# Scatter-adds of a mixture-of-experts tile loop in two chains, with a second sum buffer in DRAM

## The chip, the cores and the metric

The program runs on the 8 cores of one Trainium2 chip, every core with its own rows of the output and no traffic between cores. The metric is the device time of the slowest core in microseconds (us). A change under about 0.5% can't be told from none in this kernel.

## The reference, cut to what matters

One transformer layer on an input of 2 x 8192 x 1024 in fp32. First causal attention over layer-normed rows, added to x. Then a feed-forward part, whose result is what the change moves about:

```python
shape = x.shape
xt = x.reshape(-1, DIM)                    # layer-normed rows, DIM 1024
weights, indices = _gate(xt, gate_w)       # 4 of 16 experts for each row
c = c.at[jnp.arange(T)[:, None], indices].add(weights)
h1 = jnp.einsum('td,edi->tei', xt, w1)
h3 = jnp.einsum('td,edi->tei', xt, w3)
a = jax.nn.silu(h1) * h3
y = jnp.einsum('tei,eid,te->td', a, w2, c)
z = jax.nn.silu(xt @ ws1) * (xt @ ws3) @ ws2   # the shared expert
return (y + z).reshape(shape)
```

and the layer's result is x + y + z. Each core has 2048 rows (16 slots of 128), so 8192 pairs of row and expert.

## The kernel before

**Attention, about the first 800 us.** TensorE walks over 72 jobs (a panel of keys by a slot of 128 own rows); as each slot is finished, SyncE stores x + attention of the slot to `out` in DRAM (`s.dma_start(out_d[n], acc(n))`) and its normed rows in bf16 to `xr_d`.

**Shared expert and routing.** The shared expert's up part is 32 units (`shared_up(k)`, 4 groups of 512 rows, 8 units of 16 matmuls of 512 columns each), its down part 16 units (`shared_down(tt)`, 16 matmuls each, into the one PSUM tile `PB`). ScalarE takes a down unit's result to SBUF (`z_evac`, buffers `ZB` and `ZL`), GpSimd adds it to `out` with an accumulating DMA. Units 0 to 15 of the up part and 0 to 7 of the down part come ahead of the expert tiles (`NG_EARLY = 2` groups); the others are laid between the expert tiles by two tables, `SUP_AT` and `SDN_AT`, one up unit every second tile in two stretches, one down unit every fourth. Between the early units TensorE also ranks the rows and builds the token lists (`ranks`, `token_list(0..3)`).

**Expert tiles.** The pairs are sorted by expert and cut in 79 tiles of 128 rows (`NTILE`). Tile i takes: a gather of its rows from `xr_d` into `XIN` (`rows(i)`, `NXIN = 4` buffers), transposes (`rows_turn`), 64 matmuls up (`up(i)`, L1384), 8 matmuls down (`down(i)`, L1401), two evacuations scaled by the gate into `YS[i % 4]` (VectorE the first half, L1018, ScalarE the second, L1220), and a scatter-add of the 128 rows to `out` (`add_tile(i)`, L634). Weights come by `weights13` (L605) and `weights2` (L613) into four buffers each; where the expert has not changed in its buffer, the index is out of bounds and the DMA moves nothing, but it is issued. Two tiles can hold the same row, so a scatter-add starts only when the one before it has landed: the list `CHAIN` holds the 79 tiles and the 8 late shared results in one order, and `add_out` counts their landings.

**GpSimd's order** is written by hand. In pass i of its loop it issues `rows(i + 4)`, waits for the chain and issues `add_tile(i - 2)`, then a late shared result if one is due, then `weights13(i + 4)` (which waits for `up(i)`) and `weights2(i + 3)` (which waits for `down(i - 1)`). What stands behind a wait for the chain waits too. All these DMAs go through GpSimd's one queue (q0).

```python
w.wait_ge(add_out, 16 * CHAIN_AT[("tile", i)])
g.indirect_dma_start(out_rows, bass.IndirectOffsetOnAxis(ap=SIDX[:, i:i + 1], axis=0),
                     ys(i)[:, :], None, bounds_check=last_row, oob_is_err=False,
                     compute_op=ALU.add).then_inc(add_out, 16)
```

TensorE's order of the tile loop is `up(i)`, `down(i - 1)`, `rows_turn(i + 2)`, then what `late(i)` says.

Of the kernel before, what the change touches and what calls it, by code (L numbers as in the profile page):

```python
# [14 lines left out]
D = 1024  # L15
# [18 lines left out]
NXIN = 4  # L34
# [54 lines left out]
NG_EARLY = 2  # L89
# [22 lines left out]
ROUTE = {6: [("rank", 0)], 13: [("list", 0)], 15: [("list", 1)]}  # L112


SUP_AT = {8 * g + b: 4 + 36 * (g - NG_EARLY) + 2 * b for g in range(NG_EARLY, 4) for b in range(8)}
SDN_AT = {4 * g + r: 22 + 36 * (g - NG_EARLY) + 4 * r for g in range(NG_EARLY, 4) for r in range(4)}


def late(i):
    return [("sup", k) for k in SUP_AT if SUP_AT[k] == i] + [("sdown", t) for t in SDN_AT if SDN_AT[t] == i]  # L120

CHAIN = []
for _i in range(NTILE + 2):
    if _i >= 2:
        CHAIN.append(("tile", _i - 2))
    CHAIN += [("shared", t) for t in SDN_AT if SDN_AT[t] + 1 == _i]
CHAIN_AT = {x: n for n, x in enumerate(CHAIN)}


def tensor_order():
# [15 lines left out]
    for k in range(8 * NG_EARLY):  # L148
        o += ROUTE.get(k, []) + [("sup", k)]
    o += [("sdown", 0), ("list", 2), ("sdown", 1), ("list", 3)]  # L150
    o += [("sdown", t) for t in range(2, 4 * NG_EARLY)]
    o += [("xtp", 0), ("xtp", 1)]
    for i in range(NTILE + 1):
# [6 lines left out]
        o += late(i)  # L160
    return o


PE = tensor_order()
# [7 lines left out]
NS_UP = 32  # L172
# [32 lines left out]
def build_program():  # L205
# [15 lines left out]
    out_rows = out_d.rearrange("s p d -> (s p) d")  # L221

    with contextlib.ExitStack() as stk:
# [8 lines left out]
        def ps(name, shape, dt):  # L232
# [50 lines left out]
               at("APRL", A_Q, 4096, BF16)]  # L283
        ZB = [at(f"ZB{i}", A_Q + 4 * KB * i, D, F32) for i in range(4)] + [
            at(f"ZB{i + 4}", A_ACC + 16 * KB + 4 * KB * i, D, F32) for i in range(2)]
        ZL = [at(f"ZL{i}", A_Q + 16 * KB + 4 * KB * i, D, F32) for i in range(2)]
# [4 lines left out]
            at(f"YS{i + 2}", A_Q + 8 * KB + 4 * KB * i, D, F32) for i in range(2)]  # L291
        AT = at("AT", A_STG + 8 * KB, 1024, BF16)
        XIN = [at(f"XIN{i}", A_LANE + 4 * XW * i, XW, F32) for i in range(3)] + [at("XIN3", o + 1280, XW, F32)]
# [118 lines left out]
        z_out = [sem(f"z_out{i}") for i in range(6)]  # L412
# [10 lines left out]
        r_gsc, gsc_out, add_out = sem("r_gsc"), sem("gsc_out"), sem("add_out")  # L423
# [65 lines left out]
        def sil_s(k):  # L489
            n = S_AT[("sup", k)] % 2  # L490
            return (SILE if k < 8 * NG_EARLY else SIL)[:, n * 512:(n + 1) * 512]
# [11 lines left out]
        def ys(i):  # L503
            return YS[i % 4]
# [59 lines left out]
        def gpsimd(g):  # L564
# [92 lines left out]
            for i in range(NXIN):  # L657
                rows(i)
# [926 lines left out]
```

## Time and profile before

| what | value |
|---|---|
| median of 3 runs | 1658.43 us (1652.58 to 1658.64) |
| the profiled execution | 1655.52 us, span of its slowest core (core 6) 1653.9 us |
| spans of the 8 cores | 1637.4 to 1653.9 us |
| TensorE busy | 1374.7 us, 83% of the span |
| GpSimd busy | 418.7 us, 25% |
| GpSimd's DMA queue q0 | 53.7% of the 16 engines' span |

A span runs from the first to the last instruction of a core. PE is TensorE, DVE VectorE, ACT ScalarE, POOL GpSimd, SP SyncE; a "DMA share" is the mean busy share of the core's 16 DMA engines, and "DMA GB/s" what they moved. Instructions are counted busy without their waits.

### The profile page before, as it was taken

Reading aid. Unit: us, or ns where it says so; the run is one execution under the profiler, and the core shown is the slowest. Engines: PE = TensorE matmul, PEld = TensorE weight load, DVE = VectorE, ACT = ScalarE, POOL = GpSimd, SP = SyncE. Lnnn points to the kernel's source line nnn. Section 1 sums busy time; section 2 is a strip of 40 time slices with the busy share of each in tenths; the row PEclk is TensorE's granted clock in tenths of the full one; section 3 lists DMA queues with packets and bytes.
Section 4 is the critical chain, followed back from the end, with each engine's and each line's share of the span. In section 5 each row is a group of like instructions: output and inputs, shape, how many; then the busy total and the mean of one; then the engine's idle time right before and its main releaser. Section 6 shows DMA issues by size and latency. Waiting matters only on the chain.

```text
span 1653.9 us, 31753 instructions; the slowest of 8 cores (1637.4 to 1653.9 us)
## 1 busy us (share of the span) xinstructions
PE 1374.7 (83%) x11669; PEld 857.6 (52%) x11840; DVE 626.8 (38%) x1238; ACT 669.0 (40%) x1058; POOL 418.7 (25%) x393
## 2 busy tenths in 40 slices
PE   2799999999999898886796499887587889896782
PEld 1344454555455444443442377665466667675571
DVE  4544337465655667563671022221111122221110
ACT  3665446546656576653211133232222223232220
POOL 1000000000000000000023255554455554655442
PEclk9899999999999999997899799999888999998975
DMA  7444576557647575574126998797877777757864
GB/s 171 138 110 111 115 141 138 131 115 154 134 94 158 139 166 136 145 147 121 62 102 103 229 217 154 132 228 178 163 127 139 159 153 158 161 88 154 190 108 64
DMA packets 70601, 232.83 MB, mean 141 GB/s; under 512 B 27632, under 2 KB 28144, under 8 KB 60848
## 3 DMA queue, kind: packets, MB, share of 16 engines
q0 software_dynamic: 49664, 167.46, 53.7%
q1 hardware_dynamic: 20784, 63.32, 11.3%
q8 instruction: 97, 1.59, 0.4%
q14 instruction: 56, 0.46, 0.1%
HBM read 491.89 MB, written 96.08 MB: 356 GB/s over the span
## 4 chain that ended last, share of the span: by engine, by line
DMA 41%; PE 40%; issue 8%; DVE 5%; ACT 3%; POOL 1%; POOLq 0%; DVEq 0%; SPq 0%; ACTq 0%
DMA out<-YS,SIDX 29%; PE S L1269 13%; PE PB L1285 10%; PE S L1325 4%; PE T L1239 4%; PE S L1297 3%; DMA out<-ZL 3%; PE S L1251 2%; DMA out<-ZB 2%; DMA STG<-x_seq 2%; DMA XIN<-xr_d,TOKI 1%; DMA STG<-x_own 1%; PE S L1384 1%; DMA out<-ACC 1%; DVE SM L757 1%
## 5 line engine op out<-in xcount | busy, mean ns | idle before, releaser
L1384 PE MATMUL S<-XT,W 128*128 128x128 bf16 x5056 | 313.6, 226 | 6.2 <-DMA W<-wb,WIX 5.2
L1384 PEld LDWEIGHTS S<-XT,W 128*128 128x128 bf16 x5056 | 305.3, 102 | 12.5 <-issue 6.8
L1269 PE MATMUL S<-K,Q 128*128 128x512 bf16 x1073 | 251.6, 386 | 12.5 <-DVE ACC L797 7.3
L1285 PE MATMUL PB<-V,PTS 128*128 128x512 bf16 x1035 | 242.8, 383 | 3.1 <-issue 0.4
L1011 DVE TENSOR_TENSOR AT<-SIL,S 128x512 bf16<-128x512 f32 x79 | 54.3, 687 | 500.4 <-PE S L1384 500.4
L634 POOL DMA_INDIRECT out<-YS,SIDX x79 | 127.2, 1610 | 214.9 <-DMA out<-YS,SIDX 167.2
L1269 PEld LDWEIGHTS S<-K,Q 128*128 128x128 bf16 x1088 | 106.0, 99 | 139.8 <-issue 23.7
L562 POOL DMA_DIRECT2D wb<-w_img x32 | 16.6, 519 | 625.3 <-PE S L1269 625.3
L1285 PEld LDWEIGHTS PB<-V,PTS 128*128 128x128 bf16 x1088 | 104.3, 99 | 114.4 <-issue 5.0
L1220 ACT ACTIVATE YS<-PB,CK 128x512 f32<-128x512 f32 x79 | 54.3, 687 | 247.6 <-DVE CKD L1004 138.1
L1104 ACT COPY PTS<-T 128x1024 bf16<-128x1024 bf16 (+1 forms) x72 | 69.4, 963 | 201.8 <-PE T L1239 201.7
L1401 PE MATMUL PB<-W,AT 128*128 128x512 bf16 x554 | 134.9, 384 | 4.3
L1239 PE MATMUL T<-IDB,XIN 128*128 128x128 bf16 x632 | 54.4, 236 | 100.4 <-DMA XIN<-xr_d,TOKI 100.4
L1204 ACT COPY XT<-T 128x1024 bf16<-128x1024 bf16 x79 | 79.5, 1007 | 104.4 <-PE T L1239 104.3
L1325 PE MATMUL S<-XF,SHW 128*128 128x512 bf16 x506 | 119.4, 394 | 0.5 <-issue 0.2
L757 DVE TENSOR_REDUCE SM<-S 128x1 f32<-128x1024 f32 (+1 forms) x56 | 64.8, 1157 | 128.7 <-PE S L1269 128.7
L1239 PEld LDWEIGHTS T<-IDB,XIN 128*128 128x128 bf16 x632 | 45.0, 106 | 124.9 <-issue 113.4
L605 POOL DMA_INDIRECT W<-wb,WIX x79 | 84.3, 1067 | 33.0 <-issue 18.8
L1212 ACT ACTIVATE SIL<-S 128x512 f32<-128x512 f32 x79 | 47.2, 597 | 108.8 <-PE S L1384 108.8
L1401 PEld LDWEIGHTS PB<-W,AT 128*128 128x128 bf16 x632 | 59.0, 99 | 58.1 <-issue 7.1
L783 DVE SCALAR_TENSOR_TENSOR ACC<-ACC,SM,PB 128x1024 f32<-128x1024 f32 x56 | 71.6, 1278 | 45.7 <-PE PB L1285 45.6
L613 POOL DMA_INDIRECT W<-w_img,WIX x79 | 79.5, 1006 | 24.6 <-issue 23.3
(151 smaller groups left out, 1634.4 us busy)
## 6 DMA issues: line engine op xcount, KB each, us to landing
STG<-x_seq SPq DMA_DIRECT2D x64, 512.0 KB, 5.6
wb<-w_img POOLq DMA_DIRECT2D x32, 1024.0 KB, 10.8
STG<-x_own SPq DMA_DIRECT2D x16, 512.0 KB, 5.3
ACC<-x_own SPq DMA_DIRECT2D x16, 512.0 KB, 6.8
out<-ACC SPq DMA_DIRECT2D x16, 512.0 KB, 6.1
xr_d<-HI SPq DMA_DIRECT2D x16, 256.0 KB, 3.4
SHW<-w_img POOLq DMA_DIRECT2D x2, 2048.0 KB, 22.6
out<-ZB POOLq DMA_DIRECT2D x8, 512.0 KB, 39.2
```

The costliest lines, as they stand in the source:

```text
L605: g.indirect_dma_start(W13[wi(i)][:, :], None, wb13, bass.IndirectOffsetOnAxis(ap=WIX[:, i:i + 1], axis=0), bounds_check=last, oob_is_err= ...
L613: g.indirect_dma_start(W2[wi(i)][:, :], None, w2_img[0:NW, :], bass.IndirectOffsetOnAxis(ap=WIX[:, i:i + 1], axis=0), bounds_check=last, o ...
L634: g.indirect_dma_start(out_rows, bass.IndirectOffsetOnAxis(ap=SIDX[:, i:i + 1], axis=0), ys(i)[:, :], None, bounds_check=last_row, oob_is_ ...
L757: v.reduce_max(smc(C_NRM + j % 2), src, axis=AX.X, negate=True).then_inc(mx_done, 1)
L783: v.scalar_tensor_tensor(acc(m), acc(m), smc(C_ALPHA + j % 3), PB[:, :], ALU.mult, ALU.add).then_inc(ac_done, 1)
L1204: s.copy(two(XT, i, D), tb(("xtp", i))[:, :]).then_inc(x_ev, 1)
L1239: i = t.transpose(tb(x)[:, c * 128:(c + 1) * 128], src[:, c * 128:(c + 1) * 128], IDB[:, :])
L1269: i = t.matmul(sbuf_s(x)[:, bank * 512:(bank + 1) * 512], own_q(Q, m, d), K[:, d * 1024 + bank * 512:d * 1024 + (bank + 1) * 512], start=( ...
L1285: i = t.matmul(PB[:, h * 512:(h + 1) * 512], PTS[:, lo:lo + 128], V[:, kt * D + h * 512:kt * D + (h + 1) * 512], start=(kt == 0), stop=(kt ...
L1325: i = t.matmul(sbuf_s(x)[:, part * 512:(part + 1) * 512], SHW13[half][:, lo:lo + 128], XF[:, g * 4096 + d * 512:g * 4096 + (d + 1) * 512], ...
L1384: ins = t.matmul(sbuf_s(x)[:, part * 512 + c * 128:part * 512 + (c + 1) * 128], W13[wi(i)][:, lo:lo + 128], two(XT, i, D)[:, d * 128:(d + ...
L1401: ins = t.matmul(PB[:, h * 512:(h + 1) * 512], two(AT, i, 512)[:, c * 128:(c + 1) * 128], W2[wi(i)][:, lo:lo + 512], start=(c == 0), stop= ...
```

## The change

The sum is held in two DRAM buffers: `out` and a new `out2`. All 32 up units and 16 down units of the shared expert now run ahead of the expert tiles; SyncE stores their results to `out2` with plain stores (no adding). Even tiles are scatter-added to `out`, odd ones to `out2`, each with a chain of its own. When both chains have ended, 16 accumulating DMAs from DRAM to DRAM add `out2` to `out`, 512 KB each. The gather gets 7 buffers in place of 4; `YS` stays at 4 buffers.

```diff
-NXIN = 4
+NXIN = 7
+NYS = 4
...
-NG_EARLY = 2
...
-    for k in range(8 * NG_EARLY):
+    for k in range(NS_UP):
         o += ROUTE.get(k, []) + [("sup", k)]
-    o += [("sdown", 0), ("list", 2), ("sdown", 1), ("list", 3)]
-    o += [("sdown", t) for t in range(2, 4 * NG_EARLY)]
+    o += [("sdown", t) for t in range(NSLOT)]
...
-        o += late(i)
...
-    out_rows = out_d.rearrange("s p d -> (s p) d")
+    out2 = nc.dram_tensor("out2", [NSLOT, 128, D], F32).ap()
+    sums = [out_d, out2]
+    sum_rows = [x.rearrange("s p d -> (s p) d") for x in sums]
...
-        ZB = [at(f"ZB{i}", A_Q + 4 * KB * i, D, F32) for i in range(4)] + [
-            at(f"ZB{i + 4}", A_ACC + 16 * KB + 4 * KB * i, D, F32) for i in range(2)]
-        ZL = [at(f"ZL{i}", A_Q + 16 * KB + 4 * KB * i, D, F32) for i in range(2)]
+        ZB = [at(f"ZB{i}", A_Q + 16 * KB + 4 * KB * i, D, F32) for i in range(4)]
...
+        def ys_free(w, i):
+            if i >= NYS:
+                w.wait_ge(add_out[i % 2], 16 * ((i - NYS) // 2 + 1))
...
# SyncE
+            for tt in range(NSLOT):
+                w.wait_ge(z_ev, 2 * tt + 2)
+                s.dma_start(out2[tt], z_buf(tt)[:, :]).then_inc(z_out[tt % 4], 16)
...
# GpSimd
-            def add_early(tt):
-                w.wait_ge(z_ev, 2 * tt + 2)
-                g.dma_start(out_d[tt], z_buf(tt)[:, :], accum_op=ALU.add).then_inc(z_out[tt % 6], 16)
             def add_tile(i):
                 w.wait_ge(y_ev0, i + 1)
                 w.wait_ge(y_ev1, i + 1)
-                w.wait_ge(add_out, 16 * CHAIN_AT[("tile", i)])
-                g.indirect_dma_start(out_rows, ...
+                w.wait_ge(add_out[i % 2], 16 * (i // 2))
+                g.indirect_dma_start(sum_rows[i % 2], ...
-                                     compute_op=ALU.add).then_inc(add_out, 16)
-            def add_late(tt):
-                w.wait_ge(z_ev, 2 * tt + 2)
-                w.wait_ge(add_out, 16 * CHAIN_AT[("shared", tt)])
-                g.dma_start(out_d[tt], z_buf(tt)[:, :], accum_op=ALU.add).then_inc(add_out, 16)
+                                     compute_op=ALU.add).then_inc(add_out[i % 2], 16)
...
+            w.wait_ge(s_y, 16)
+            weights13(2)
+            weights13(3)
+            w.wait_ge(s_y, 2 * NSLOT)
+            wait_z(w, NSLOT - 1)
+            for i in range(4, NXIN):
+                rows(i)
...
-                for tt in SDN_AT:
-                    if SDN_AT[tt] + 1 == i:
-                        add_late(tt)
...
-            w.wait_ge(add_out, 16 * len(CHAIN))
+            for c in range(2):
+                w.wait_ge(add_out[c], 16 * ((NTILE + 1 - c) // 2))
+            for tt in range(NSLOT):
+                g.dma_start(out_d[tt], out2[tt], accum_op=ALU.add, max_dma_last_dim=4096).then_inc(sum_out, 16)
+            w.wait_ge(sum_out, 16 * NSLOT)
```

## Rows read from the trace of the kernel before

**Rows 1.** The page: TensorE's busy time and the 40 slices.
```profile
PE 1374.7 (83%) x11669; PEld 857.6 (52%) x11840; DVE 626.8 (38%) x1238; ACT 669.0 (40%) x1058; POOL 418.7 (25%) x393
...
PE   2799999999999898886796499887587889896782
...
DMA  7444576557647575574126998797877777757864
```

**Rows 2.** The page: the chain that ended last, by line.
```profile
DMA out<-YS,SIDX 29%; PE S L1269 13%; PE PB L1285 10%; PE S L1325 4%; PE T L1239 4%; PE S L1297 3%; DMA out<-ZL 3%; PE S L1251 2%; DMA out<-ZB 2%; DMA STG<-x_seq 2%; DMA XIN<-xr_d,TOKI 1%; DMA STG<-x_own 1%; PE S L1384 1%; DMA out<-ACC 1%; DVE SM L757 1%
```

**Rows 3.** Waits from 932 us on: waiter, releaser, us in total, times, longest.
```profile
POOL out L634 <- DMA out<-YS,SIDX: 167.2, 53, 8.8
...
PE T L1239 <- DMA XIN<-xr_d,TOKI: 100.4, 26, 11.3
...
POOL out L641 <- DMA out<-YS,SIDX: 45.0, 7, 8.5
```

**Rows 4.** Instructions that read YS: ns min/median/max, first and last start; landing times.
```profile
L634 POOL DMA_INDIRECT out<-YS,SIDX x79: 1552/1612/1632, 951.9 to 1643.1; - x79
...
DMA to landing us min/median/max: 2.7/6.9/13.6
```

**Rows 5.** Stretches in time: length, busy per engine, TensorE's granted clock, DMA share, DMA GB/s.
```profile
807.00:867.00 60.00, 59.49 (x315) 28.78 (x319) 45.81 (x113) 11.25 (x18) 10.50 (x5) 0.98 0.19 70
888.00:932.00 44.00, 13.94 (x67) 5.96 (x66) 0.00 (x0) 4.31 (x8) 6.63 (x8) 0.69 1.02 150
932.80:1621.40 688.60, 577.96 (x6610) 442.49 (x6688) 135.70 (x329) 193.02 (x267) 357.84 (x311) 0.91 0.76 160
1621.40:1653.90 32.50, 0.29 (x2) 0.00 (x0) 0.75 (x1) 0.69 (x1) 6.21 (x4) 0.54 0.38 60
960.00:1020.00 60.00, 59.58 (x698) 44.76 (x705) 15.69 (x37) 19.88 (x28) 30.78 (x27) 1.00 0.89 186
```

**Rows 6.** The chain of waits, 860 to 950 us: start, us, what.
```profile
863.79 3.45 PE S L1325 x16
867.25 1.73 PE PB L1339 x8
...
876.46 3.41 PE PB L1339 x15
...
880.68 1.90 PE PB L1339 x8
...
888.28 36.34 DMA out<-ZB
...
933.41 14.48 DMA W<-wb,WIX
```

**Rows 7.** Instructions of TensorE in time around the first tile and around tile 55.
```profile
932.87 3.73 PE L1384 MATMUL S<-XT,W 128*128 128x128 bf16 x64 [0.96 <-ACT XT L1204]
...
1451.65 3.74 PE L1384 MATMUL S<-XT,W 128*128 128x128 bf16 x64
...
1457.40 3.74 PE L1384 MATMUL S<-XT,W 128*128 128x128 bf16 x64
```

**Rows 8.** The same in the stretch of lower granted clock before the end.
```profile
1599.80 4.37 PE L1384 MATMUL S<-XT,W 128*128 128x128 bf16 x64
...
1606.62 4.37 PE L1384 MATMUL S<-XT,W 128*128 128x128 bf16 x64
```

**Rows 9.** Instructions of GpSimd in time, one pass of its loop.
```profile
1444.23 1.62 POOL L634 DMA_INDIRECT out<-YS,SIDX  x1 [1.64 <-DMA out<-YS,SIDX]
...
1450.09 1.62 POOL L634 DMA_INDIRECT out<-YS,SIDX  x1 [0.30 <-issue]
```

**Rows 10.** The chain of waits at the end.
```profile
1635.83 6.56 DMA out<-YS,SIDX
...
1643.15 1.55 POOL out L634
```

**Rows 11.** Stretches that hold accumulating DMAs alone (columns as in rows 5).
```profile
1628.00:1650.00 22.00, 0.00 (x0) 0.00 (x0) 0.00 (x0) 0.00 (x0) 4.66 (x3) 0.50 0.47 72
...
921.00:936.00 15.00, 9.06 (x89) 5.93 (x90) 0.00 (x0) 4.68 (x7) 2.81 (x3) 0.74 1.06 210
```

**Rows 12.** The page: DMA issues, KB each, median us to landing.
```profile
out<-ACC SPq DMA_DIRECT2D x16, 512.0 KB, 6.1
...
out<-ZB POOLq DMA_DIRECT2D x8, 512.0 KB, 39.2
```

More of the change, by code:

```diff
@@ L108, in on_dve @@
     return what in ("glo", "glog")
[L112 to L129, printed above, removed]
+ROUTE = {6: [("rank", 0)], 13: [("list", 0)], 15: [("list", 1)], 17: [("list", 2)], 19: [("list", 3)]}
 def tensor_order():
@@ L171 @@
 T_AT = {x: n for n, x in enumerate(T_USE)}
-NS_UP = 32
 class Once:
@@ L656, in gpsimd @@
             w.wait_ge(gsc_out, 16)
-            for i in range(NXIN):
+            for i in range(4):
                 rows(i)
@@ L982, in vector @@
             ones_a(3)
+            mul(16)
             ones_b(3)
+            mul(17)
             w.wait_ge(l_mm, 4)
@@ L995, in vector @@
             w.wait_ge(r_done, 1)
+            for k in range(19, NS_UP):
+                mul(k)
             for i in range(NTILE + 1):
@@ L1014, in vector @@
                     w.wait_ge(ck_done, i)
-                    wait_z(w, 4 * NG_EARLY - 1)
-                    if i >= 5:
-                        w.wait_ge(add_out, 16 * (CHAIN_AT[("tile", i - 5)] + 1))
+                    wait_z(w, NSLOT - 1)
+                    ys_free(w, i - 1)
                     v.tensor_scalar(ys(i - 1)[:, 0:512], PB[:, 0:512], CK[:, (i - 1) % 4:(i - 1) % 4 + 1], None,
                                     ALU.mult).then_inc(y_ev0, 1)
-                for what, k in late(i):
-                    if what == "sup":
-                        mul(k)
         def scalar(s):
@@ L1193, in scalar @@
             s.activation(EXPS[:, :], LOG[:, :], AF.Exp).then_inc(r_exp, 1)
-            for k in range(8 * NG_EARLY):
+            for k in range(NS_UP):
                 silu(k)
-            for tt in range(4 * NG_EARLY):
+            for tt in range(NSLOT):
                 z_evac(tt)
@@ L1223, in scalar @@
                     xev(i + 2)
-                for what, k in late(i):
-                    if what == "sup":
-                        silu(k)
-                    else:
-                        z_evac(k)
         T_KEY = {k: n + 1 for n, k in enumerate(k for what, k in T_USE if what == "keytp")}
@@ L1489, in tensor @@
                     rows_turn(i + 2)
-                for what, k in late(i):
-                    if what == "sup":
-                        shared_up(k)
-                    else:
-                        shared_down(k)
         with nc.Block() as block:
```

81 lines of the change are left out of this document (30 added, 51 removed).

## The prediction

> **What bounds the kernel now.** I read the page first. TensorE is busy 83% of the span, and the slices show where it is not: they are 9s over most of attention, and from the 23rd slice on (about 910 us) they go down to 4 and seldom reach 9, while the DMA slices are highest there [rows 1]. Next the chain that ended last: 29% of the whole span is one kind of work, the scatter-adds of the tiles, and another 3% the late shared results in the same chain [rows 2]. So the expert stage is a chain of DMAs and not of matmuls. The waits from 932 us on say the same from GpSimd's side: 167.2 us in 53 waits of a scatter-add for the one before it, 45.0 us more for a late shared result behind a scatter-add. TensorE's own wait is 100.4 us in 26 times for gathered rows [rows 3]; I read this as the same cause one step on, since the gather stands behind the chain's wait in GpSimd's order. The stretches give the size: 578.0 of 688.6 us busy from the first tile's matmuls to the last, a DMA share of 0.76, and then 32.5 us with almost no TensorE at all, in which four scatter-adds follow each other [rows 5]. A link of the chain costs (1643.1 - 951.9) / 86 = 8.04 us, from the first to the last scatter-add, with 79 tiles and 8 late results in between [rows 4]; the median landing is 6.9 us of it, the rest is wake-up and issue.
>
> Ahead of the tiles there is a second loss: between 888 and 932 us TensorE is busy 13.9 us of 44, with the DMA engines full (share 1.02) [rows 5]. The chain of waits names it: 36.3 us for a ZB buffer whose accumulating DMA is not through, and right after the first tiles 14.5 us for weights that were asked for late [rows 6].
>
> **Part 1: the whole shared expert ahead of the tiles.** Sixteen up units with the rank and two lists took 60 us (807 to 867) at full TensorE [rows 5]. Sixteen more with the other two lists cost 60 us again at the most: up units end at 927 in place of 867.25. A down unit is 3.4 us of matmul and a short gap for its evacuation; from 876.46 to 880.68 is 4.22 us [rows 6]. I take 4.25. Sixteen of them: 68 us, to 995. This supposes that nobody waits for a ZB buffer. There are four, a buffer is needed again after 17 us, and SyncE's plain store of the same size lands in 6.1 us median, where the accumulating one took 39.2 behind the weight loads in GpSimd's queue [rows 12]. If that cover failed, a wait as before (36 us) would come back; I keep it for the upper end. From the last down unit to the first tile's matmuls 2 us passed (931 to 932.87 [rows 6, 7]), so the tiles start at 997 in place of 933: **+64 us**. The stall on weights (14.5 us) should go: those loads are now asked for after down unit 7, some 30 us before they are needed. It is inside the next term.
>
> Waits that come new: GpSimd waits for all stores of z before `rows(4)` to `rows(6)`; behind it stand `rows(7)` and `weights13(4)`. The last store lands about 6 us after 995, so these go out by about 1005, and tile 4 needs them at 997 + 4 x 5.75 = 1020. Covered. VectorE's list work now has the `mul` of units 16 to 18 between it; it is busy 45.8 of 60 us in that stretch [rows 5], so it keeps up.
>
> **Part 2: the tile stage.** With the chain cut in two, a scatter-add has two tile periods for its 6.9 us plus 1.1 us. What is next?
>
> - TensorE: with nothing to wait for, tile to tile is 1457.40 - 1451.65 = 5.75 us at a granted clock of 1.00 [rows 7], and 6.82 us at the lower one near the end [rows 8]. The late shared work is gone from the stage. 79 x 5.75 = 454 us at the least, 79 x 6.82 = 539 us if the clock stayed low. In the stretch from 960 to 1020, TensorE without idle time, the grant was 1.00 [rows 5]; it falls after idle time, and idle time is what goes. So I stay near the first.
> - GpSimd: it still issues four indirect DMAs for each tile. One unblocked pass, from one scatter-add to the next, is 5.86 us [rows 9]. 79 x 5.86 = 463 us. This is right beside TensorE, and no wait of GpSimd can be made up.
> - The DMA engines: 0.76 x 688.6 = 523 us of work in this stage [rows 5]. The eight late adds leave it. Three scatter-adds alone took 0.47 x 22 = 10.3 us of the engines, 3.4 each; packed behind each other at a share of 1.06 the accumulating DMAs moved 210 GB/s, so 0.524 MB in 2.5 us [rows 11]. So between 523 - 27 = 496 us (nothing gets denser) and 523 - 20 - 79 x 0.9 = 432 us (every scatter-add at the packed rate) are left.
>
> The floor is 463 us by GpSimd, the DMA engines want 432 to 496. From 960 to 1020 the kernel already ran with TensorE full at a DMA share of 0.89 [rows 5], so a share of 0.9 does not stall it, but bursts of weights will. I take 6.2 us for a tile, 79 x 6.2 = 490 us, against 688.6: **-198 us**. Low end 463, high end 553 (7.0 a tile; a share that is held at 0.9 with 496 us of DMA work gives 551).
>
> **Part 3: the end.** Before, 32.5 us passed after the last matmul, since four scatter-adds were still queued [rows 5]. Now at most the last one of each chain: 0.75 us evacuation, 6.6 us to landing [rows 10], a little for a backed-up GpSimd and some 4 us that stand after the last landing in the trace too: 14 us. **-18 us.**
>
> Then comes what was not there: 16 accumulating DMAs of 512 KB, DRAM to DRAM, with nothing beside them. No row shows this form. Below: the packed rate from SBUF, 16 x 2.5 = 40 us [rows 11]. Above: the rate of single ones, 16 x 3.4 = 54 us, and three halves of it for a source that is read from DRAM as well (three streams in place of two): 82 us. They wait for nothing between each other, and issues cost GpSimd about 1 us each, so they are packed; but all eight cores do it at once. I take 3.3 us each and 3 us for the last landing: **+56 us**, ends 43 and 84.
>
> A page speaks against the lower end here. The Trainium skill (HBM Reference, Specifications) gives some 358 GB/s for each core when both cores of a memory domain stream. The pass reads 16.8 MB and writes 8.4 MB, so an estimate by that page is 70 us and the sum would be 14 us higher; no stretch of the trace before shows such a pass.
>
> **Sum.** +64 - 198 - 18 + 56 = -96 us. The profiled execution had a span of 1653.9 us and 1655.5 us in all, 3 us under the median of the runs. 1655.5 - 96 = 1559.5; I say **1560 us**, 5.9% under the median.
>
> **Rivals.**
>
> - *The stage becomes bound by the DMA engines (or memory), and the final pass is dear.* Stage 553 in place of 490, pass 76 in place of 56: 1560 + 63 + 20 = 1643 at the full price of both, 1600 to 1643 for parts of it. For it: shares over 1.0 exist, and TensorE idled in them when it waited for the queue's order [rows 5]. Against it: the average is 0.76.
> - *The two chains do not come apart (slower).* Both go through the same queue and the same 16 engines. If two scatter-adds in flight just landed twice as late, a tile would cost a link as before: 79 x 8.04 = 635 us in place of 490, so 1560 + 145 = 1705 us. It decides from 490 + 98 = 588 us for the stage, 7.4 us a tile, a landing of about 14 us in each chain. Against it: the engines work 3.4 of the 6.6 us of a scatter-add alone [rows 10, 11], half of its landing is latency that can overlap. The Trainium skill says that descriptors of one ring are consumed in ring order (DMA: Bandwidth & Descriptors, Queues, rings and completion order), so a scatter-add lands behind the weight load issued ahead of it; the landings of up to 13.6 us agree [rows 4].
> - *Everything packs well:* stage 463, pass 43: 1560 - 27 - 13 = 1520 us.
> - *The longer front is hidden nowhere* is no rival but certain: TensorE is full there. It is why the gain is not 200 us.
>
> **Numbers.** Forecast, 1530 to 1600: 0.62. DMA-bound and dear, 1600 to 1650: 0.18. Packs well, under 1530: 0.12. Chains stay tied, over 1650: 0.08. The range reaches into both neighbours, 1515 to 1630. Measurement of this kernel tells about 0.5% from no change, so under 1650 is faster: 0.91; 1650 to 1667: 0.02; over: 0.07.
>
> **What would show it.** First L1384 near 997 us; no wait for ZB or for the first weights; TensorE's wait for XIN down from 100 us to under 30; GpSimd's wait for the chains under 40 us; tile to tile about 6.2 us at a DMA share near 0.9; last matmul near 1487; then one stretch of about 56 us with DMA alone. I am wrong if the landing of the scatter-adds grows to 12 us and more, if the share stays at 1.0 with TensorE idle, or if the last pass takes over 80 us.

## The result: 1.8% slower, and the profile after

The changed kernel took 1678.2 to 1696.0 us in four executions, the kernel before on the same chip 1652.6 to 1658.6 in three. The ratio is 1.018, with an interval of 1.011 to 1.026. The forecast was 1560 us and faster. In some executions of any of these kernels, whatever the kernel, a few cores run longer at a lower granted clock (with them the first four of the changed kernel have a median of 1740.0 us); the ratios leave these out, and in the profile after they are cores 0 and 1, so the readings below are of cores 3 and 6.

First the spans of the cores in the profile after.

```profile
core 2: 1660.7 us, clock 0.947
core 3: 1685.2 us, clock 0.941
...
core 5: 1634.9 us, clock 0.937
core 6: 1616.7 us, clock 0.942
```

Before, the eight cores lay within 17 us of each other. Now one half of the chip (cores 4 to 7) ends at 1617 to 1635 us, and of the other half cores 2 and 3 at 1661 and 1685. The metric is the slowest core, so the better half counts for nothing.

The tile stage of core 3 and then of core 6: TensorE's matmuls up (count, ns, first and last start).

```profile
L1350 PE MATMUL S<-XT,W x5056: 216/219/314, 997.7 to 1602.9; 128*128 128x128 bf16 x195
```

```profile
L1350 PE MATMUL S<-XT,W x5056: 216/219/314, 994.5 to 1525.2; 128*128 128x128 bf16 x195
```

Both begin where the prediction had them, at 997 us. From there to the last matmul it is 534 us on core 6 and 609 us on core 3, which answers to the 688.6 us of [rows 5]; 490 were predicted. What TensorE waited for in the stage (waiter, releaser, us, times, longest), core 3:

```profile
PE S L1350 <- issue: 68.9, 115, 1.3
PE PB L1367 <- issue: 20.6, 36, 1.0
...
POOL out L621 <- DMA out<-YS,SIDX: 1.7, 1, 1.7
```

and core 6:

```profile
POOL out L621 <- DMA out<-YS,SIDX: 88.8, 25, 10.0
PE S L1350 <- DMA W<-wb,WIX: 51.0, 21, 7.0
PE PB L1367 <- DMA W<-w_img,WIX: 6.4, 6, 2.1
```

The wait for gathered rows, 100.4 us in [rows 3], is gone on both. So is nearly all of the chain's wait on core 3 (1.7 us in place of 167.2). On core 6, where the DMA engines are busy to 0.95 (below), TensorE waits 57 us for weights. On core 3 it waits for no transfer. Instead TensorE stops 151 times for "issue", 89.5 us in short pauses of 1.3 us at most, which no semaphore of the profile explains. Many of them lie inside the 64 matmuls of a tile, between which the program has no wait at all. The same 400 us of core 3 and of core 6 (columns as in rows 5):

```profile
1010.00:1410.00 400.00, 337.90 (x4076) 255.94 (x4074) 78.47 (x204) 111.30 (x152) 233.45 (x203) 0.94 0.87 187
```

```profile
1010.00:1410.00 400.00, 355.18 (x4708) 297.00 (x4706) 92.23 (x232) 128.88 (x177) 264.95 (x229) 0.96 0.95 199
```

Core 3 is "busy" 338 us and yet gets through some 51 tiles (203 instructions of GpSimd, about four a tile) where core 6 gets through 57. A good part of its loss hides inside busy time. Part of that is the clock: the mean grant is 0.94 here. Over the 609 us of the stage that costs up to 0.06 x 609 = 37 us, an estimate. In time it looks like this on core 3, TensorE and then GpSimd:

```profile
1306.04 3.81 PE L1350 MATMUL S<-XT,W 128*128 128x128 bf16 x64
...
1312.80 2.73 PE L1350 MATMUL S<-XT,W 128*128 128x128 bf16 x46
1316.55 0.44 PE L1350 MATMUL S<-XT,W 128*128 128x128 bf16 x5 [1.03 <-issue]
1318.07 1.54 PE L1350 MATMUL S<-XT,W 128*128 128x128 bf16 x13 [1.08 <-issue]
```

```profile
1314.70 0.98 POOL L613 DMA_INDIRECT XIN<-xr_d,TOKI  x1 [0.27 <-issue]
1315.95 1.61 POOL L621 DMA_INDIRECT out<-YS,SIDX  x1 [0.27 <-issue]
```

One tile's 64 matmuls take 3.81 us. A later one's take 6.8 us, with two pauses inside, while GpSimd issues indirect DMAs back to back; its last 13 matmuls need 0.12 us each in place of 0.06, at a mean grant of 0.51 (half speed) from 1318 to 1320 us. The trace of before has these pauses too, on its core 1, a core that the prediction didn't look at:

```profile
PE T L1239 <- DMA XIN<-xr_d,TOKI: 63.1, 13, 12.9
PE S L1384 <- issue: 26.9, 54, 1.1
```

There they cost next to nothing, as far as the equal spans tell: the chain of scatter-adds held all cores to the same pace, and TensorE would have waited for rows in that time anyway. The core that the prediction read (6) has none.

Last the added pass on core 6, from GpSimd's timeline and its landing times, and then on core 3.

```profile
1541.07 13.59 POOL L667 DMA_DIRECT2D out<-out  x16 [6.17 <-DMA out<-YS,SIDX]
```

```profile
DMA to landing us min/median/max: 5.0/30.8/62.1
```

```profile
L667 POOL DMA_DIRECT2D out<-out x16: 933/3206/5587, 1619.4 to 1627.3; - x16
```

The pass starts 12 to 13 us after the last matmul and ends the span: 1616.7 - 1541.1 = 75.6 us on core 6, 1685.2 - 1619.4 = 65.8 us on core 3.

### The profile page after: what moved, and what is told of

Read it like the earlier page. It is cut to its first block, busy times and chain, and to the rows that moved or that the text cites. A ratio compares the mean times of both kernels' runs of the same rounds, so it can differ in the third digit from the quotient of the medians.

```text
span 1782.0 us, 31933 instructions; the slowest of 8 cores (1616.7 to 1782.0 us)
## 1 busy us (share of the span) xinstructions
PE 1440.6 (81%) x11840; PEld 864.9 (49%) x11840; DVE 625.2 (35%) x1238; ACT 667.6 (37%) x1058; POOL 415.9 (23%) x393
## 2 busy tenths in 40 slices
DMA packets 72904, 238.07 MB, mean 134 GB/s; under 512 B 28144, under 2 KB 28656, under 8 KB 63408
## 4 chain that ended last, share of the span: by engine, by line
PE 72%; issue 12%; DVE 5%; DMA 4%; ACT 3%; POOL 1%; another core or an unknown queue 1%; DVEq 0%; SPq 0%; ACTq 0%; POOLq 0%
PE S L1350 19%; PE S L1235 12%; PE PB L1367 10%; PE PB L1251 9%; PE S L1291 6%; PE T L1205 5%; PE PB L1305 3%; PE S L1263 3%; PE S L1217 3%; DMA out<-ACC 1%; DVE SM L739 1%; DMA STG<-x_own 1%; DMA out<-YS,SIDX 1%; DMA STG<-x_seq 1%; DVE ACC L779 1%
## 5 line engine op out<-in xcount | busy, mean ns | idle before, releaser
L1350 PE MATMUL S<-XT,W 128*128 128x128 bf16 x5056 | 349.0, 225 | 151.5 <-issue 149.8
L1251 PE MATMUL PB<-V,PTS 128*128 128x512 bf16 x1088 | 247.9, 380 | 0.0
L1367 PE MATMUL PB<-W,AT 128*128 128x512 bf16 x632 | 194.5, 464 | 2.2 <-issue 2.0
L1083 ACT COPY PTS<-T 128x1024 bf16<-128x1024 bf16 (+1 forms) x72 | 69.4, 964 | 197.6 <-PE T L1205 197.6
L1291 PE MATMUL S<-XF,SHW 128*128 128x512 bf16 x512 | 114.4, 386 | 3.4 <-DVE APR L804 3.4
L1367 PEld LDWEIGHTS PB<-W,AT 128*128 128x128 bf16 x632 | 68.5, 115 | 91.3 <-issue 54.2
L613 POOL DMA_INDIRECT XIN<-xr_d,TOKI x79 | 77.1, 976 | 63.5 <-DMA out<-ZB 36.7
L1030 ACT ACTIVATE V<-STG,SM 128x1024 bf16<-128x1024 f32 x64 | 79.5, 1243 | 6.2
```

The costliest lines, as they stand in the source:

```text
L1030: s.activation(dst, stg(what, k), AF.Identity, scale=lc(ln, RSTD), bias=lc(ln, NMR)).then_inc(ln_norm, 1)
L1251: i = t.matmul(PB[:, h * 512:(h + 1) * 512], PTS[:, lo:lo + 128], V[:, kt * D + h * 512:kt * D + (h + 1) * 512], start=(kt == 0), stop=(kt ...
L1291: i = t.matmul(sbuf_s(x)[:, part * 512:(part + 1) * 512], SHW13[half][:, lo:lo + 128], XF[:, g * 4096 + d * 512:g * 4096 + (d + 1) * 512], ...
L1350: ins = t.matmul(sbuf_s(x)[:, part * 512 + c * 128:part * 512 + (c + 1) * 128], W13[wi(i)][:, lo:lo + 128], two(XT, i, D)[:, d * 128:(d + ...
L1367: ins = t.matmul(PB[:, h * 512:(h + 1) * 512], two(AT, i, 512)[:, c * 128:(c + 1) * 128], W2[wi(i)][:, lo:lo + 512], start=(c == 0), stop= ...
```

## Experiments

The theory after this reading: the second chain works, but GpSimd's DMA instructions, now with no chain between them, hold TensorE back on the cores of one half. Rivals: the traffic of the weights or of the scatter-adds does it; the instruction stream of TensorE comes too slowly; the data of those cores is unlucky; or the last pass alone makes the kernel slower. Other chips were used than for the first comparison. On some the slower half was cores 4 to 7, on two (that of e13, e14 and e15, and that of e16 and e17) cores 0 to 3; "slow half" is below the half with the pauses. Within it the cores differ too: at four DMA instructions a tile two of the four cores (4 and 6, or core 2 above) take 538 to 585 us for the stage, the other two 595 to 627. The figures below are of the slower two unless it says otherwise.

### Without the last pass

```diff
-            for tt in range(NSLOT):
-                g.dma_start(out_d[tt], out2[tt], accum_op=ALU.add, max_dma_last_dim=4096).then_inc(sum_out, 16)
-            w.wait_ge(sum_out, 16 * NSLOT)
```

> The changed kernel without the last pass: the 16 DMAs that add out2 to out are left out, so the output lacks the odd tiles and the shared expert. Theory A (the expected gain was lost in three places: the last pass costs more than the 56 us I gave it, TensorE on cores 0 to 3 is short of instructions in the tile stage, and the queue of weight loads holds it up on cores 4 to 7) expects the span of every core to fall by the pass and nothing else: 66 to 75 us on each core, fast runs near 1613 us on core 3. Rival B (the pass costs about what I said, all else is in the tile stage): 50 to 58 us, near 1627 us.

Measured: ratio 0.979 (0.974 to 0.984) to the kernel before. Against 1.018 with the pass (on another chip) that is 0.039 x 1660 = 65 us, which agrees with the 65.8 us of core 3. Without it the kernel is only 2.1% faster, although the best half is at 1533 to 1542 us:

```profile
core 3: 1532.7 us, clock 0.962
...
core 5: 1620.5 us, clock 0.958
...
core 7: 1616.5 us, clock 0.959
```

So the pass turns the sign, and the two halves' difference, 80 us, is there without it.

### One chain with all else kept

```diff
-                w.wait_ge(add_out[i % 2], 16 * (i // 2))
-                g.indirect_dma_start(sum_rows[i % 2], ...
+                w.wait_ge(add_out[0], 16 * i)
+                g.indirect_dma_start(sum_rows[0], ...
```

> The changed kernel with all 79 tiles in one chain to out; out2 holds the shared expert alone, and the last pass stays. It tells what the second chain itself is worth. If the chain bounds the stage as before, a tile costs one link of about 8.0 us, the stage 79 x 8.0 = 635 us on all cores, and the whole about 1745 us, with cores 4 to 7 some 110 us longer than with two chains and cores 0 to 3 only 20 to 50 us longer, since their stage is already about 610 us with two chains for another reason. If the second chain gave nothing, all cores stay where they are (1605 to 1694 us).

Measured: ratio 1.059 (1.054 to 1.064), spans 1720 to 1759 us. The stage took 611 to 621 us on the better half (core 3 from 994.9 to 1605.9) and 625 to 650 us on the other. Against the run without the pass, on the same chip, the two chains are worth about 90 us on the better half, but only 13 and 50 us on the two slowest cores (5 and 7). The chain's wait of core 3 is back, and the wait for weights with it:

```profile
POOL out L621 <- DMA out<-YS,SIDX: 189.1, 65, 9.0
PE S L1349 <- DMA W<-wb,WIX: 118.8, 37, 8.7
```

### No traffic of weights

```diff
+            few = g.to_reg(127)
-                                     bounds_check=last, ...
+                                     bounds_check=last if i < 4 else few, ...
```

> The changed kernel with the weight loads of tiles 4 to 78 cut by their bound to those that fall on expert 0 (almost none); every instruction is still there, the outputs are those of stale weights. Theory A1 (traffic of the DMA engines and of memory slows the supply of TensorE's instructions on cores 0 to 3): idle time of TensorE in the up matmuls that ends by issue falls on core 3 from 69 us to under 25, and the stage there from 611 to about 520 us. Rival A2 (the stream of small matmuls alone outruns the supply on these cores, whatever the traffic): it stays at 60 us or more. On cores 4 to 7 both expect the 45 to 60 us of waits for weights to be gone and the stage at 79 x 5.9 = 466 to 480 us.

Measured: 1674.8 us. Cores 1 and 5:

```profile
1010.00:1410.00 400.00, 400.00 (x5580) 334.70 (x5579) 110.26 (x279) 153.24 (x210) 321.64 (x280) 1.00 0.76 125
```

```profile
PE S L1351 <- issue: 68.6, 115, 1.3
PE PB L1368 <- issue: 19.3, 36, 0.8
```

```profile
1010.00:1410.00 400.00, 338.44 (x4031) 254.74 (x4031) 77.05 (x200) 110.82 (x152) 231.92 (x201) 0.93 0.55 93
```

On the better half TensorE never stops and the stage is 453 us, the floor of 79 x 5.75. On the slow half nothing changes (1001.4 to 1614 us), at a DMA share of 0.55. The traffic of weights is not the cause there; on the better half the 57 us of waits go with it. (Loads that fall on expert 0 were kept.)

### The two batches of the input swapped between the halves

```diff
-        b, c4 = c // 4, c % 4
+        b, c4 = 1 - c // 4, c % 4
```

> The changed kernel, cores 0 to 3 with the second batch and cores 4 to 7 with the first. If the short supply of instructions belongs to the place of the cores, cores 0 to 3 stay the ones with issue idle time in the up matmuls (core 3 about 69 us) and the longest spans (1650 to 1690), cores 4 to 7 at 1605 to 1640. If it belongs to the data (which tiles load weights, how many rows are padding), the two halves change places.

Measured: 1695.4 us, and the slow cores stayed where they were:

```profile
core 3: 1636.6 us, clock 0.940
...
core 5: 1664.8 us, clock 0.945
...
core 7: 1693.5 us, clock 0.940
```

The better half has at most 0.3 us of pauses, cores 4 to 7 have 61 to 90. So the pauses go with the core's place and not with its data.

### More instructions for TensorE, the same work

```diff
-    ins = t.matmul(PB[:, h * 512:(h + 1) * 512], AT..., W2[wi(i)][:, lo:lo + 512], ...)
+    for u in range(2):
+        ins = t.matmul(PB[:, h * 512 + u * 256:...], AT..., W2[wi(i)][:, lo + u * 256:...], ...)
```

> The changed kernel with each down matmul of 512 columns cut into two of 256: 16 more instructions of TensorE for a tile (176 in place of 160, weight loads counted), the same columns. Theory A (on one half of the chip the supply of instructions bounds the stage, some 20 to 21 instructions a us) expects the cores of that half to need 10% more time from the first to the last up matmul, about 600 to 655 us on the slowest, with more idle time by issue, and the cores of the other half, which are not bound by it, to stay within 10 us of 525 to 535. Rival B (those cores are slow for another reason, the clock or the memory): all cores within 10 us of before this edit.

Measured: 1692.8 us. The slow half's stage, to the last matmul down, is 623 us on core 5, against 616 us in the run without the pass and 628 us in the next one on the same chip, and 603 us on core 7. One instruction in ten more costs nothing that shows, so the rate of TensorE's instructions alone doesn't bound the stage.

### The last pass as a plain copy

```diff
-    g.dma_start(out_d[tt], out2[tt], accum_op=ALU.add, max_dma_last_dim=4096)
+    g.dma_start(out_d[tt], out2[tt], max_dma_last_dim=4096)
```

> The changed kernel with the last pass as 16 plain copies from out2 to out, without adding, so the output lacks the even tiles and the attention: same queue, same descriptors of 4 KB, two streams through memory in place of three. Without the pass a core ends about 13 us after its last matmul, with the adding pass 88 to 100 us after it. If the pass is bound by what it moves through memory, the copy costs two thirds, about 50 us; if by the adding in the DMA engines (a plain packet of 4 KB takes 0.19 us and an adding one 0.43 in the trace), less than half, 25 to 35 us; if by the issue from the one queue, it stays at 70 to 80 us.

Measured: 1670.1 us. The pass lasts 1596.1 - 1542.9 = 53 us on core 3 and 1667.5 - 1633.3 = 34 us on core 5, which runs it while the other half has already ended. A copy moves two streams of 8.4 MB and an adding pass three; 53 us against 76 to 83 us for the adding pass on the half where it runs on all cores at once (75.6 on core 6 above, 82.8 on core 3 in the run of the split down part) is nearly that ratio, which speaks for bytes as its price. On core 5 the copy takes half of the adding pass (34 against 65.4 us in the run of the split down part), so a share of the adding itself isn't ruled out.

### Other matmuls for the same tile, and the same edit on the kernel before

The up part as 16 matmuls of 512 columns and 4 transposes, 72 instructions of TensorE a tile (matmuls and weight loads) in place of 160. The cut shows the operands alone:

```diff
-    W13[wi(i)][:, lo:lo + 128], two(XT, i, D)[:, d * 128:(d + 1) * 128], ...
+    two(XT, i, D)[:, d * 128:(d + 1) * 128], W13[wi(i)][:, lo:lo + 512], ...
```

> The changed kernel with the up matmuls turned round: the rows are the stationary side and 512 columns of weights the moving one, 16 matmuls in place of 64, then 4 transposes of the activations for the down part. 72 instructions a tile in place of 160; TensorE's time for a tile about 16 x 0.216 + 4 x 0.07 + 0.5 + 1.73 + 0.4 for the wait on the transposed tile = 6.3 us in place of 5.75. Theory A: idle time by issue is gone on all cores, the two halves of the chip become equal, the stage is 500 to 530 us everywhere (GpSimd and the DMA queue), and the whole 1605 to 1625 us, 2 to 3.5% faster than the kernel before. Rival B (the half is slow for another reason than the number of instructions): the slow half stays at 590 to 610 us for the stage, the whole at 1680 to 1700.

> The kernel before (one chain, late shared units) with the same turn of the up matmuls. Its stage is bound by the chain of scatter-adds, 8.0 us a link, on all cores. Theory A: TensorE's instructions were no bound here, so no gain: within 0.5% of the kernel before, 1650 to 1665 us. Rival B (the turn helps by itself, whatever the chain): 1 to 3% faster, which would take it away from the two chains in the run beside this one.

Measured, as ratios: 0.998 (0.995 to 1.001) on the changed kernel, 1.001 (0.997 to 1.004) on the kernel before. It gives the 1.8% back and no more. On the slow half it does help: in the profile cores 4 and 5 take 574 and 571 us from the first to the last matmul up, where the run of the split down part on the same chip has 582 and 620, and the issue pauses of core 5 fall from 95 to 26 us. So the number of TensorE's instructions seems to have a part in the loss, but with less than half of them the stage is still some 40 us above the better half's 522 to 540. The remaining idle time has another face. Core 7, one of two cores (6 and 7) that ended later in this execution than in those behind the ratio:

```profile
1303.69 0.39 PE L1222 MATMUL T<-IDB,AH 128*128 128x128 bf16 x4
...
1306.10 0.60 ACT L1201 ACTIVATE SIL<-S 128x512 f32<-128x512 f32 x1 [2.77 <-remote]
...
1310.55 0.42 DVE L991 COPY AT<-T 128x512 bf16<-128x512 bf16 x1 [8.68 <-remote]
...
1311.34 1.01 PE L1383 MATMUL PB<-W,AT 128*128 128x512 bf16 x2 [6.81 <-issue]
```

TensorE's four transposes are done at 1304.1 by the records, and VectorE, which waits for them, starts its copy at 1310.55. GpSimd issues four indirect DMAs in between. The same is found on the whole half: from 1010 to 1490 us the copy starts within 0.5 us of the end of the transposes for every recorded tile of cores 0 to 3, and on each of cores 4 to 7 it starts more than 1 us after it 6 to 11 times, by up to 10.9 us. Whether VectorE sees TensorE's work late or is held up itself, the records don't tell.

### No traffic but the gathers, plain scatters, no scatters, no weight issues

These four tell the traffic from the instructions. The edits, in their order:

```diff
# e9: weights (as in e3) and scatters issued, nearly all indices out of bounds
+            none_row = g.to_reg(0)
-                                     ys(i)[:, :], None, bounds_check=last_row, ...
+                                     ys(i)[:, :], None, bounds_check=none_row, ...
# e10: plain scatters
-                                     compute_op=ALU.add).then_inc(add_out[i % 2], 16)
+                                     ).then_inc(add_out[i % 2], 16)
# e11: no scatter instruction
-                if i >= 2:
-                    add_tile(i - 2)
# e12: no weight instructions in the loop
-                if i + 4 < NTILE:
-                    weights13(i + 4)
-                if 1 <= i and i + 3 < NTILE:
-                    weights2(i + 3)
```

Where loads are left out, TensorE's waits for them are too.

> The kernel after, with the weight loads of tiles 4 and on and all scatter-adds kept as instructions but moving nothing (every index is out of bounds), so that the tile stage moves only the gathers; the sums lack the tiles. Theory T (the scatter-adds' traffic holds TensorE back on one half of the chip): no issue wait of TensorE is left beyond some 10 us in the stage, and the stage takes about 455 us on all eight cores. Theory I (the issue of GpSimd's DMA instructions does it, whatever they move): on the slow half the issue waits stay at about 65 us + 19 us and the stage near 610 us, as in the run without weights. Theory P (neither; TensorE's own work on those cores): the same as I. The end is some 75 us earlier only if the last pass is dearer behind scatter-adds; it should stay about 80 us.

> The kernel after, with the 79 scatters as plain writes in place of adds; the sums are not formed. T in its form 'reading and adding is the cost': the stage of the slow half falls from about 610 to under 550 us. I and P: it stays at 590 to 620 us on the slow half, with issue waits near 85 us, and gets a little shorter (up to 20 us) on the other half, since an adding packet takes longer than a plain one.

> The kernel after without the 79 scatter instructions at all, the other three DMA instructions of each tile are kept; the sums lack the tiles. I: the bursts go where the scatters' issues go, so the issue waits of the slow half fall from about 85 to under 30 us and its stage to under 540 us, and T says the same here (the run with empty scatters tells the two apart). P: issue waits stay near 85 us and the stage near 600 us on that half.

> The kernel after without the two weight DMA instructions of each tile (tiles from 4 on take the old weights); gathers and scatter-adds are kept. I in its form 'number of GpSimd's DMA instructions': four a tile become two, so the issue waits of the slow half fall to about half, 40 us, and its stage to about 550 us. If only the scatters' issues matter, or P: as in the run with empty weight loads, issue waits 68 us + 19 us and the stage about 610 us on that half, 453 us on the other.

| run | DMA instructions a tile | time, us | stage from first to last matmul up, core 5 | core 1 | issue pauses of core 5, us |
|---|---|---|---|---|---|
| only gathers move data | 4 | 1691.8 | 609 us | 450 us | 91.4 |
| scatters plain | 4 | 1681.3 | 620 us | 462 us | 94.0 |
| no scatters | 3 | 1550.7 | 469 us | 450 us | 10.7 |
| no weight issues | 2 | 1555.5 | 456 us | 450 us | 3.0 |

Core 5 in the first, the third and the fourth of them:

```profile
PE S L1352 <- issue: 70.3, 123, 1.2
PE PB L1369 <- issue: 21.1, 34, 0.8
```

```profile
1010.00:1410.00 400.00, 336.07 (x4038) 253.88 (x4038) 77.52 (x201) 110.54 (x152) 231.09 (x200) 0.94 0.16 36
```

```profile
PE S L1348 <- issue: 10.7, 18, 1.3
```

```profile
1010.00:1410.00 400.00, 391.57 (x5340) 323.10 (x5340) 103.82 (x268) 146.43 (x201) 196.55 (x201) 0.99 0.57 149
```

```profile
PE S L1346 <- issue: 3.0, 5, 1.1
```

```profile
1010.00:1410.00 400.00, 398.30 (x5508) 331.77 (x5506) 105.42 (x279) 150.88 (x207) 177.17 (x137) 1.00 0.76 123
```

With four DMA instructions a tile the pauses stay even when the DMA engines are idle five sixths of the time (share 0.16). With three or two they nearly go, at shares of 0.57 and 0.76, on all four cores of the slow half (stages of 460 to 469 and 453 to 456 us). So it is not the bytes. An instruction whose indices are out of bounds still sends its packets, though: a core's DMA engines moved 72904 packets with only gathers as in the kernel after, and 51300 without the weight instructions. The instructions and their packets are therefore not told apart. Plain scatters do shorten the better half's stage, from 518 to 530 us to 453 to 472, with all traffic of weights in place, and don't help the other.

### Memsets in place of the DMA instructions, and three of four

```diff
# e13: no weight instructions in the loop, but
+                for n in range(2):
+                    w.wait_ge(dum, 2 * i + n)
+                    g.memset(DUM[:, :], 0.0).then_inc(dum, 1)
# e14: weights13 kept, only this left out
-                if 1 <= i and i + 3 < NTILE:
-                    weights2(i + 3)
```

> The kernel after, with the two weight DMA instructions of each tile left out as in the run before, but two memsets of 4 KB a partition put in their place, so that GpSimd is about as busy as in the kernel after (tiles from 4 on take old weights). Theory D (it is the DMA instructions): as without weight issues, the slow half's stage is about 455 us and its issue waits under 10 us. Theory B (any work of GpSimd at 75% and more of a tile): issue waits come back to 65 us and more and the stage goes to about 600 us on that half.

> The kernel after without the second weight DMA instruction of each tile alone: three DMA instructions a tile, about 3.6 us of GpSimd (tiles from 4 on take old weights for the down part). Theory D with a gradual dependence: between the runs with 3.0 us a tile (stage 469 us, issue waits 26 us) and with 4.6 us (610 us, 88 us) on the slow half, so about 500 us and 40 us. With a threshold above 3.6 us: under 475 us. If the empty instructions are the harmful ones: under 460 us as well.

Measured: 1555.7 and 1568.7 us. GpSimd of the memset run, core 1 (busy us, mean ns), and what TensorE lost there:

```profile
L665 POOL MEMSET DUM<- 128x1024 f32 x140 | 175.5, 1253 | 8.3
L624 POOL DMA_INDIRECT out<-YS,SIDX x70 | 111.5, 1593 | 20.5 <-issue 18.9 <-ACT YS L1193 1.6
```

```profile
PE S L1352 <- issue: 2.2, 2, 1.2
```

With 68.9 us of gathers GpSimd is busy 356 of these 400 us, 89%, more than the 80% of the run without weight traffic, and TensorE runs at its floor (stage 452 us). GpSimd's busy time alone is not the cause; its DMA instructions are. With three a tile, core 1, in the slow half of that chip, took 475 us from the first matmul up to the last and paused 14.6 us:

```profile
PE S L1348 <- issue: 14.6, 29, 1.2
```

The dependence is steep (slowest core of each run): 2 a tile 456 us, 3 a tile with one of the four left out 469 to 475 us, 4 a tile 605 to 627 us.

### A complete version with three DMA instructions a tile

The second weight matrix is brought to bf16 beside the first ahead of time, so that one indirect DMA loads both; five buffers of 24 KB and five streams of tiles.

```diff
-NSTR = 4
+NSTR = 5
-    wb13 = nc.dram_tensor("wb13", [NW, 8192], BF16).ap()
+    wb = nc.dram_tensor("wb", [NW, 12288], BF16).ap()
-        NCV = 32
+        NCV = 48
-                if i + 4 < NTILE:
-                    weights13(i + 4)
-                if 1 <= i and i + 3 < NTILE:
-                    weights2(i + 3)
+                if 1 <= i and i + 4 < NTILE:
+                    weights(i + 4)
```

> A complete version of the kernel after with three DMA instructions a tile: w2 is brought to bf16 ahead of time beside w13, in rows of 24 KB, so that one indirect DMA loads both; 5 weight buffers and 5 streams of tiles in place of 4. Theory D: issue waits of the slow half 30 to 50 us, its stage 470 to 510 us, the other half's 460 to 490 us, last pass about 70 us: 997 + 490 + 13 + 68 = 1570 us, a ratio of 0.95 (0.94 to 0.97), unless the 16 more conversions hold up attention. Rival (the gaps come with TensorE's load as such, whatever GpSimd issues): the slow half's stage stays near 600 us and the time at 1660 us or over.

Measured: ratio 0.994 (0.990 to 0.998), 0.6% faster than the kernel before and 2.4% faster than the changed one. Core 5 and core 3 (3 is in the slow half of that chip):

```profile
L1337 PE MATMUL S<-XT,W x5056: 216/219/314, 1066.6 to 1540.4; 128*128 128x128 bf16 x195
```

```profile
400.00:800.00 400.00, 359.64 (x2364) 187.19 (x2362) 231.21 (x420) 232.37 (x400) 14.99 (x29) 0.95 0.84 152
```

```profile
L1337 PE MATMUL S<-XT,W x5056: 216/219/314, 1036.3 to 1556.5; 128*128 128x128 bf16 x195
```

```profile
PE PB L1353 <- issue: 19.5, 39, 0.9
PE S L1337 <- issue: 16.3, 37, 1.1
```

The stage was 474 us on core 5, as expected, and 520 us on core 3, 10 us above the range, with 36 us of pauses: a complete version with three DMA instructions a tile still loses on the slow half. And it began at 1036 to 1067 us in place of 997: with 16 more conversions beside it the DMA share of attention is 0.84 from 400 to 800 us, where it was 0.60 in the kernel before, and attention ended 40 to 60 us later. Half of what the stage won back went out again at the front. The expectation of 1570 us lies 80 us below the 1650.0 us of core 3. 39 us of that is the front, which it had named and priced at nothing, 34 us the stage (524 us to its last matmul in place of 490) and 10 us the last pass (1650.0 - 1572.2 = 77.8 us in place of 68).

### The conversions moved behind attention

Ten of the 16, and all of them, issued by GpSimd after its last load for attention:

```diff
+                    for e in range(NEXP - NLATE, NEXP):
+                        convert(g, e, 2)
```

> The complete version with one weight load a tile, 10 of the 16 conversions of w2 issued after attention in place of beside it. If their traffic beside attention was the loss: first expert matmul at about 1010 us (997 before the conversions, 1036 to 1066 with all 16 beside attention), stage 474 to 520 us as in the run before, end 13 us, last pass about 70 us: 1600 to 1615 us, a ratio of 0.96 to 0.975. If the conversions only move the delay (the first weights come late behind them): first expert matmul at 1040 us and more, a ratio of 0.985 to 1.0.

> The same with all 16 conversions of w2 after attention. Attention as in the kernel before, shared up units from 807 us; the conversions take about 165 us of all engines (0.2 more share over 800 us), so the first weights can't leave before about 970 us: first expert matmul near 1000 to 1030 us. Ratio 0.96 to 0.985.

Measured: with ten late, 1648.8 and 1637.7 us in the two executions that can be compared, against 1659.7 to 1682.0 us of the kernel before, too few for an interval; the tiles began at 1027 to 1066 us all the same. The cause was another: TensorE's last matmul of scores came at 751.8 us on core 1, where it came at 806.1 us with all conversions beside attention, but then the last stores of finished rows to `out`, issued at 804.6 us among the ten conversions (from 803.2 us on), took some 40 us to land. ScalarE waited for such a store, VectorE for ScalarE, and TensorE for VectorE:

```profile
ACT ACC L1108 <- DMA out<-ACC: 53.9, 3, 41.2
PE T L1195 <- DVE HI L783: 41.9, 1, 41.9
```

With all late, ratio 1.015 (1.006 to 1.025): the tiles began at 1086 to 1099 us. TensorE's token lists waited for a multiplication of GpSimd that stands behind GpSimd's own wait for the conversions to land (69.4 us on core 1):

```profile
PE T L1326 <- POOL LB L623: 63.4, 1, 63.4
```

So moving the conversions behind attention, in one burst, doesn't free the 40 to 60 us.

## Why the prediction was wrong

Its steps against what was measured (us; core 3 stands for the half that set the time):

| step | predicted | core 6 | core 3 |
|---|---|---|---|
| first tile's matmuls | 997 | 994.5 | 997.7 |
| tile stage | 490 (463 to 553) | 534.3 | 608.8 |
| last matmul to the pass (the last landing) | 14 | 12.3 | 12.9 |
| last pass | 56 (43 to 84) | 75.6 | 65.8 |
| span | 1557 | 1616.7 | 1685.2 |

- **The front** (+64) was right within 3 us, and so was the cover: no wait of TensorE for a `ZB` buffer, since SyncE's store landed in 2.6 us median, even less than the 6.1 us it was priced by.
- **The end** was right.
- **The two chains come apart**, as forecast. The rival that had them tied is refuted: the chain's wait is 1.7 us on core 3 and 88.8 us on core 6. That is still a little over half of [rows 3], and not the under 40 us of the prediction's own signs. The run with one chain puts their worth at about 90 us on the better half.
- **The last pass** was undersized by 10 to 20 us, within its range. The step that failed is "three halves of it for a source that is read from DRAM" kept for the upper end alone, with 3.3 us each as the middle. The plain copy shows that on the better half the price goes nearly by the bytes. The estimate by the Trainium skill (HBM Reference, Specifications), 70 us, lay between the two cores and was the better one: 25.2 MB in 75.6 us is 333 GB/s.
- **The tile stage** is where the sign was lost. TensorE's "454 us at the least" is true, and runs without weight traffic reach it, on one half. Two things stand above it. On the better half the bursts of weights, which the 6.2 us a tile were to cover, cost 57 us of waits: 534 us, inside the range. It takes weights and adding scatters together: without the one the stage is 450 us from the first to the last matmul up, with plain scatters in place of the other 453 to 472, against 518 to 530 with both. On the other half it is 609 us, outside it. The failed step is the one on GpSimd: "it still issues four indirect DMAs for each tile", 5.86 us a pass, was taken as a load on GpSimd alone, that lies beside TensorE. The runs show that it isn't harmless there: at four a tile without a chain's wait between them TensorE pauses for some 90 us on that half and loses some 65 us more within busy time, of which the lower clock is up to 37 us by the estimate above. With one of the four left out it loses 10 to 25 us against the 450 us of the better half, in the complete version with three some 45 us on its slowest core (520 against 472 to 477), and memsets that keep GpSimd as busy cost 2.5 us. With a stage of 490 us on all cores and the pass as measured, the kernel would have been near 1570 to 1580 us, an estimate.
- **None of the rivals was this one.** The slower rival had the wrong mechanism, and its 1705 us is near the measured times by chance. The rival "DMA-bound and dear" describes core 6 (1617 us) rather well; it was put at 0.18.
- **The view that would have told it** was there: the waits of core 1 before, 54 issue pauses, against none on core 6. I read the slowest core only. Before, all cores had the same chain as their bound and so nearly the same span, and equal spans hid that their slack was not equal.

Left open is what joins GpSimd's DMA instructions to TensorE, and why on one half of the chip alone. That it follows the place of the core and not its data, and that it needs the instructions and not their bytes, is shown; whether it is the instructions or their packets, and what part the number of TensorE's own instructions has, is not. One rival was never tested: the recording itself. Every execution here was recorded, and in every profile the slow half is the one with fewer semaphore records, before the change too (9639 to 10255 on cores 0 to 3 against 11438 to 11476 on cores 4 to 7; after it 9145 to 9542 against 11437 to 11676), and in the memset run, where the pauses are gone (8893 to 8919 against 9476 to 9493). So it can't be excluded that an unrecorded execution would lose less there, and the name of a releaser is less sure on that half than the length of a pause.

## What to carry to other kernels

When a bound that is common to all cores is to go, read the waits of one core from each half of the chip, not only of the slowest: small idle times with no releaser, hidden today, are the next bound. Count GpSimd's DMA instructions as a load on the whole core, empty ones too; here a fourth for each 5.75 us tile cost the slowest cores 140 us, and joining two loads won some 90 us of it back. Price a pass that only moves bytes by all its streams and all its cores, and price what an ahead-of-time conversion does to the stage that it runs beside.

## What the hardware showed that was not expected

- TensorE on one half of the chip lost 90 us in pauses and some 65 us within its busy time (609 against the floor of 454, up to 37 us of it by the clock) while GpSimd issued four indirect DMAs a tile; on the other half, at the same or a higher rate of them (280 in 400 us, GpSimd busy 80%), TensorE was at 400.00 us of 400.
- The loss stayed at a DMA share of 0.16, and it was gone with memsets in place of two of the four instructions, at a GpSimd share of 89%.
- The accumulating scatters cost the better half some 60 us of its stage against plain ones (518 to 530 against 453 to 472 us, on different chips), though both move the same rows.
- On the slow half VectorE's copy of finished transposes started up to 10.9 us after them, on the better half never more than 0.5 us.
